# Deformable sampling in a four-layer kernel: values stored without gaps, two groups per product, the right half picked out afterwards

### Which function is being tuned?

```python
def _dcnv3_core(x, offset, mask):            # B, H, W, C, G = (4, 56, 56, 256, 16), K = 9, GC = 16
    xg = x.reshape(B, H * W, G, GC)
    ...
    for cx, cy in ((x0, y0), (x0 + 1, y0), (x0, y0 + 1), (x0 + 1, y0 + 1)):
        wgt = (1 - jnp.abs(pxf - cx)) * (1 - jnp.abs(pyf - cy))
        valid = ((cx >= 0) & (cx < W) & (cy >= 0) & (cy < H)).astype(x.dtype)
        ...
        v = jnp.take_along_axis(xg, idx, axis=1)
        acc = acc + (wgt * valid)[..., None] * v
    mf = flat(mask)[..., None]
    out = (acc * mf).reshape(B, H * W, K, G, GC).sum(axis=2)
    return out.reshape(B, H, W, C)
...
y = _dcnv3_core(xp, offset, mask)
return y @ w_out + b_out
```

### What does the change do?

`v_sb` holds the 256 channels of a value column side by side, and is no longer cleared; a load takes whole rows of 256. A product takes 64 rows, 32 channels (two groups) and the band entries of both groups, 64 x 112: each half of its result is right for one group and is the wrong mix for the other. `y_ps` keeps both results (t = 0, 1) with the two channel blocks next to each other in each pixel. ScalarE multiplies the first by a column of ones and zeros per partition, and VectorE adds the second times the opposite column (`join`, for column g - 1, after `centre`). `yT` is laid out with the channel block innermost. `mask` has 8 buffers in place of 4.

```diff
-        v_sb = sb("v", [P, RING, GROUPS, 2 * GC])
+        v_sb = sb("v", [P, RING, C])
+        sides = sb("sides", [P, 2])
...
-        mask = sb("mask", [PIX, 4, KG])
+        mask = sb("mask", [PIX, COLS, KG])
...
-        yT = sb("yT", [P, 2, KC, PIX])
+        yT = sb("yT", [P, 2, PIX, KC])
...
+        def half_of(q, t):
+
+            return y_ps[:, q % 2, :, t * KC * SIDE:(t + 1) * KC * SIDE]
+
+        def turned(q):
+
+            return yT[:, q % 2].rearrange("p (b y) c -> p b (y c)", b=2)
...
             def load_v(h, c, slot):
                 for b in range(2):
                     first = (((c + h * WIDE) * 2 + b) * WIDE) * C
-                    sp.dma_start(v_sb[b * APART:(b + 1) * APART, slot, :, 0:GC],
-                                 bass.AP(xp.tensor, first, [[C, APART], [GC, GROUPS], [1, GC]])).then_inc(v_ready[slot], 16)
+                    sp.dma_start(v_sb[b * APART:(b + 1) * APART, slot], bass.AP(xp.tensor, first, [[C, APART], [1, C]]))\
+                        .then_inc(v_ready[slot], 16)
 
...
-            pool.memset(v_sb[:], 0.0).then_inc(emptied, 1)
...
-                wait(v, approved, g - 3)
-                v.tensor_tensor(mask[:, q % 4].rearrange("p (k g) -> p k g", g=GROUPS),
+                wait(v, approved, g - COLS + 1)
...
+            def join(g, q):
+                v.wait_ge(y_halved, g + 1)
+                v.scalar_tensor_tensor(out=turned(q), in0=half_of(q, 1), scalar=sides[:, 1:2], in1=turned(q), op0=ALU.mult,
+                                       op1=ALU.add).then_inc(y_taken, 1)
...
                     do(peak, 3)
+                    do(centre, 3)
+                    do(join, -1)
                     do(scale, -4)
-                    do(centre, 3)
                     do(add_x, -4)
...
                 act.wait_ge(y_made, g + 1)
 
                 wait(act, o_made, g - 1)
-                act.activation(yT[:, q % 2].rearrange("p c (b y) -> p b c y", b=2),
-                               y_ps[:, q % 2, :, 0:KC * SIDE].rearrange("p b (c y) -> p b c y", c=KC), ACT.Copy).then_inc(y_taken, 1)
+                act.activation(turned(q), half_of(q, 0), ACT.Identity, scale=sides[:, 0:1]).then_inc(y_halved, 1)
...
                 for c in range(KC):
-                    ins = pe.matmul(o_ps[0:PIX, q % 2, 0:C], yT[:, q % 2, c], wo_sb[:, c], start=(c == 0), stop=(c == KC - 1))
+                    ins = pe.matmul(o_ps[0:PIX, q % 2, 0:C], yT[:, q % 2, :, c], wo_sb[:, c], start=(c == 0), stop=(c == KC - 1))
                 ins.then_inc(o_made, 1)
 
-            v_cols = v_sb[:].rearrange("p s g e -> p s (g e)")
-
             def column(g, q, c):
 
-                for odd in range(2):
-                    for dx in range(SPAN):
-                        for b in range(2):
-                            for s in range(P // (2 * GC)):
-                                group = c * (GROUPS // KC) + 2 * s + odd
-                                at = (2 * group - odd) * GC
-                                rows = slice(b * APART, b * APART + WIDE)
-                                ins = pe.matmul(y_ps[2 * GC * s:2 * GC * (s + 1), q % 2, b, c * SIDE:(c + 1) * SIDE],
-                                                v_cols[rows, (q + dx) % RING, at:at + 2 * GC],
-                                                band[rows, q % 2, :, dx * GROUPS + group],
-                                                start=(c == 0 and odd == 0 and dx == 0), stop=(odd == 1 and dx == SPAN - 1),
-                                                skip_group_check=True)
+                for dx in range(SPAN):
+                    for b in range(2):
+                        rows = slice(b * APART, (b + 1) * APART)
+                        for s in range(P // (2 * GC)):
+                            group = c * (GROUPS // KC) + 2 * s
+                            at = dx * GROUPS + group
+                            to = y_ps[2 * GC * s:2 * GC * (s + 1), q % 2, b, 0:2 * KC * SIDE].rearrange("p (t y c) -> p c t y", t=2, c=KC)
+                            ins = pe.matmul(to[:, c],
+                                            v_sb[rows, (q + dx) % RING, group * GC:(group + 2) * GC],
+                                            band[rows, q % 2, :, at:at + 2].rearrange("p y g -> p g y"),
+                                            start=(c == 0 and dx == 0), stop=(dx == SPAN - 1), skip_group_check=True)
                 return ins
...
+    given["halves"] = np.tile(np.repeat(np.eye(2, dtype=np.float32), GC, axis=0), (P // (2 * GC), 1))
```

More of the change, by code:

```diff
@@ L546, in places, with dcn_sample @@
     return np.concatenate([own, np.broadcast_to(rest, (PIX, rest.size))], 1).astype(np.float32)
-def dcn_sample(nc, xp, om, reach, sheets, far_y, x, out, w_out, b_out, gain, bias, factor, ident, place, limit=float(REACH)):
+def dcn_sample(nc, xp, om, reach, sheets, far_y, x, out, w_out, b_out, gain, bias, factor, ident, place, halves, limit=float(REACH)):
     xv = x.rearrange("(h r g j) c -> h g r (j c)", h=2, r=PIX, g=CHUNKS)
@@ L643, in dcn_sample @@
         approved = sem("approved")
+        y_halved = sem("y_halved")
         y_taken = sem("y_taken")
@@ L655, in dcn_sample @@
         g_dma = sem("g_dma")
-        WLOADS = 8
+        WLOADS = 9
         BANDS = len(list(pieces()))
@@ L775, in _ @@
                              (gain_bc[:], row_bc(gain, PIX)), (bias_bc[:], row_bc(bias, PIX)), (fac_bc[:], row_bc(factor, PIX)),
-                             (reach_sb[:], reach), (place_sb[:], place)):
+                             (reach_sb[:], reach), (place_sb[:], place), (sides[:], halves)):
                 sp.dma_start(dst, src).then_inc(w_ready, 16)
@@ L779, in _ @@
                 load_om(g, g)
-            sp.wait_ge(emptied, 2)
+            sp.wait_ge(emptied, 1)
             spread_out(0, 0)
@@ L873, in general @@
                 for c in range(4):
-                    then(pool.tensor_tensor(g_w[:, c], g_w[:, c], mask[:, q % 4], ALU.mult))
+                    then(pool.tensor_tensor(g_w[:, c], g_w[:, c], mask[:, q], ALU.mult))
                 then(pool.tensor_scalar(g_low[:, 0], g_low[:, 0], float(h * WIDE + 1), float(2 * WIDE), ALU.add, ALU.mult))
@@ L911, in general @@
                         for p0 in range(0, P, PIECE):
-                            pool.dma_start(yT[p0:p0 + PIECE, q % 2, c], bass.AP(far_y.tensor, c * P + p0, [[1, PIECE], [C, PIX]]))\
+                            pool.dma_start(yT[p0:p0 + PIECE, q % 2, :, c], bass.AP(far_y.tensor, c * P + p0, [[1, PIECE], [C, PIX]]))\
                                 .then_inc(g_dma, 16)
@@ L948, in centre @@
                 v.wait_ge(maxed, g + 1)
-                wait(v, approved, g - 3)
-                v.tensor_tensor(mask[:, q % 4].rearrange("p (k g) -> p k g", g=GROUPS),
+                wait(v, approved, g - COLS + 1)
+                v.tensor_tensor(mask[:, q].rearrange("p (k g) -> p k g", g=GROUPS),
                                 om_sb[:, q % 4, 2 * KG:OM].rearrange("p (k g) -> p k g", g=GROUPS), spread(most_g[:], TAPS),
@@ L956, in sum_up @@
                 v.wait_ge(exped, g + 1)
-                v.tensor_reduce(total[:], mask[:, q % 4].rearrange("p (k g) -> p g k", g=GROUPS), AX.X, ALU.add).then_inc(summed, 1)
+                v.tensor_reduce(total[:], mask[:, q].rearrange("p (k g) -> p g k", g=GROUPS), AX.X, ALU.add).then_inc(summed, 1)
             def invert(g, q):
@@ L965, in divide @@
                 v.wait_ge(inverted, g + 1)
-                dst = mask[:, q % 4].rearrange("p (k g) -> p k g", g=GROUPS)
+                dst = mask[:, q].rearrange("p (k g) -> p k g", g=GROUPS)
                 v.tensor_tensor(dst, dst, spread(total[:], TAPS), ALU.mult).then_inc(masked, 1)
@@ L973, in weigh @@
                 wait(v, built, (g - 1) * TAPS)
-                v.tensor_tensor(hatm[:, q % 2], hat[:, q % 2, :, KG:2 * KG], spread(mask[:, q % 4], SH), ALU.mult)\
+                v.tensor_tensor(hatm[:, q % 2], hat[:, q % 2, :, KG:2 * KG], spread(mask[:, q], SH), ALU.mult)\
                     .then_inc(weighted, 1)
@@ L1064, in _ @@
             walk(body)(v)
+            join(NCOL - 1, COLS - 1)
             for g in range(NCOL - 4, NCOL):
@@ L1091, in exp @@
                 act.wait_ge(centred, g + 1)
-                act.activation(mask[:, q % 4], mask[:, q % 4], ACT.Exp).then_inc(exped, 1)
+                act.activation(mask[:, q], mask[:, q], ACT.Exp).then_inc(exped, 1)
             def clear(g):
@@ L3183, in network @@
               l0["b_om"], ident)
-    dcn_sample(nc, xp, om, reach, sheets, far_y, x, one, l0["w_out"], l0["b_out"], l0["ln1_g"], l0["ln1_b"], l0["gamma1"], ident, a["places"])
+    dcn_sample(nc, xp, om, reach, sheets, far_y, x, one, l0["w_out"], l0["b_out"], l0["ln1_g"], l0["ln1_b"], l0["gamma1"], ident, a["places"], a["halves"])
     mlp(nc, "m0", one, two, l0["w_fc1"], l0["b_fc1"], l0["w_fc2"], l0["b_fc2"], ident, EPS,
```

### What does the profiler show before the change?

How to read it: one execution, slowest core, us unless ns; L and a number is a source line. 1 busy time by engine, 2 the same in 40 slices (tenths; PEclk the granted TensorE clock), 3 DMA queues, 4 the chain that set the end, 5 groups by cost and what they waited for, 6 DMA issues and landing times. The chain is left out here.

```text
span 7952.2 us, 229960 instructions
## 1 busy us (share of the span) xinstructions
PE 5574.4 (70%) x91858; PEld 4449.7 (56%) x91858; DVE 4618.3 (58%) x9755; ACT 3087.9 (39%) x6093; POOL 2065.4 (26%) x1847
## 2 busy tenths in 40 slices
PE   5763444444445465777776998845888888886999
PEld 3442333333333343444445997633777777775999
DVE  5774555555555556555554665312666666665666
ACT  2332323223233211555553222201666666664222
POOL 2554545555545422100110111000111111111111
PEclk7875656666656588999998999877999999998999
DMA  3226767777667622000001111355000000001111
GB/s 98 85 71 93 108 108 108 112 109 108 106 104 111 107 76 79 25 22 22 24 24 36 42 42 40 53 104 109 14 15 15 15 15 16 15 15 27 43 42 38
DMA packets 654080, 476.48 MB, mean 60 GB/s; under 512 B 487044, under 2 KB 608553, under 8 KB 643003
## 3 DMA queue, kind: packets, MB, share of 16 engines
q1 hardware_dynamic: 653307, 466.06, 30.2%
HBM read 297.07 MB, written 181.69 MB: 60 GB/s over the span
## 5 line engine op out<-in xcount | busy, mean ns | idle before, releaser
L1158 PE MATMUL sa_y_ps<-sa_band,sa_v 62*32 62x56 f32 x50176 | 805.2, 280 | 1161.1 <-issue 782.2
L1158 PEld LDWEIGHTS sa_y_ps<-sa_band,sa_v 62*32 62x32 f32 x50176 | 689.2, 132 | 1309.1 <-issue 1307.3
L812 POOL TENSOR_TENSOR sa_part<-sa_hat,sa_hatm 112x400 f32<-112x400 f32 x1008 | 1053.3, 1082 | 1001.2 <-DVE sa_hatm L974 1001.2
L985 DVE TENSOR_TENSOR sa_wt_ps<-sa_wt_ps,sa_part 112x400 f32<-112x400 f32 x1008 | 580.9, 576 | 587.6 <-ACT sa_wt_ps L1097 567.8
L1112 ACT ACTIVATE sa_yT<-sa_y_ps 128x224 f32<-128x224 f32 x112 | 40.1, 358 | 1483.4 <-PE sa_y_ps L1158 1483.4
L1548 ACT ACTIVATE m_hT<-m_hp,m_b 128x448 f32<-128x448 f32 x504 | 320.4, 636 | 751.9 <-PE m_hp L102 542.2
L100 PE MATMUL m_yp<-m_w_high,m_h_high 128*112 128x256 f32 x1792 | 506.7, 283 | 0.0
L102 PE MATMUL m_yp<-m_w_high,m_h_low 128*112 128x256 f32 x1792 | 502.9, 281 | 0.0
L101 PE MATMUL m_yp<-m_w_low,m_h_high 128*112 128x256 f32 x1792 | 502.7, 281 | 0.0
L100 PE MATMUL sp_g_ps<-sp_x_high,sp_wq_high 128*128 128x260 f32 x1176 | 403.2, 343 | 122.6 <-ACT sp_kB L2936 107.2
L2779 POOL TENSOR_TENSOR sp_rstd<-sp_mv,sp_half 128x1 f32<-128x1 f32 x98 | 54.0, 551 | 1290.4 <-DVE sp_mv L2829 1290.4
(11 more groups left out here) (249 smaller groups left out, 14209.9 us busy)
## 6 DMA issues: line engine op xcount, KB each, us to landing
sa_band<-sheets SPq DMA_DIRECT2D x448, 154.0 KB
sheets<-sa_wt SPq DMA_DIRECT2D x224, 171.5 KB
sa_band<-sheets SPq DMA_DIRECT2D x224, 112.0 KB
m_xt<-one SPq DMA_DIRECT2D x56, 448.0 KB
two<-m_yo SPq DMA_DIRECT2D x56, 448.0 KB
sa_band<-sheets SPq DMA_DIRECT2D x224, 98.0 KB
om<-fr_oms SPq DMA_DIRECT2D x14, 1512.0 KB, 6.9
sa_om<-om SPq DMA_DIRECT2D x112, 189.0 KB, 6.9
```

The source lines that it names most:

```text
L812: pool.tensor_tensor(part[:, two, k].rearrange("p s (t g) -> p s t g", g=GROUPS), gx.to_broadcast(shape), gy.to_broadcast(shape), ALU.mult ...
L985: v.tensor_tensor(patch(k), patch(k), part[:, q % 2, k], ALU.add).then_inc(tapped, 1)
L1158: ins = pe.matmul(y_ps[2 * GC * s:2 * GC * (s + 1), q % 2, b, c * SIDE:(c + 1) * SIDE], v_cols[rows, (q + dx) % RING, at:at + 2 * GC], ban ...
```

### How long did it take before?

| what | value |
|---|---|
| measured, median of 3 | 7958.25 us |
| profiled execution | 7953.78 us, span 7952.2 us |
| sampling products, first and last start | 705.0 and 2807.3 us |
| copy of the last column's sums by ScalarE | starts at 2807.6 us |
| records of sampling products (L1158) | 50176, 448 a column, PE busy 805.2 us |
| PE idle before them | 1161.1 us, of it "issue" 782.2 us |
| from 1500 to 2000 us: PE, VectorE, ScalarE, GpSimd busy | 234.84, 275.62, 154.30, 261.53 us |
| the same stretch: granted clock, DMA share | 0.64, 0.70 |
| eviction of weights (L1104), clearing (L1097), mean | 0.82, 0.83 us |
| copy of the sums to `yT` (L1112), mean | 358 ns |

### What did the forecast say?

The prediction took VectorE's 12.2 us loop as the bound, with PE and the queues at 12 us; with some 2 us of stores it expected 14.4 us a column, 4.4 less, times 112 is 490 us: 7470 us, range 7330 to 7650.

### Did it help?

New time over old: 0.9422, so faster.

The changed kernel took 7496.37 us, the median of 4 runs (7493.23 to 7499.47); the kernel before took 7956.89 us in its own. The ratio is 0.9422, with a 95% interval from 0.9406 to 0.9438: faster by 5.8%, or 460 us. The forecast was 7470 us, with a range from 7330 to 7650.

The account below looks back on a forecast made before the run.

Parts of the forecast that it names:

- 4.4 us a column: Sampling stage: a column was to take 14.4 us in place of 18.8, times 112 columns 490 us less.
- Stores: SyncE's queue in the sampling stage: output stores in the same queue would still cost some 2 us a column.
- The step that was mis-sized on PE: PE, sampling: half the products make four instruction gaps of 2.3 us two, minus 4 us; PE's 15 us becomes 11.
- The step that was mis-sized on the queue: SyncE's queue: values in 1 KB rows need some 4 us less; column end to second next start goes from 17 to 13.
- The form of the sum: Loop through PE and the queues: period is half of queue way plus PE time, (17 + 15)/2 = 16, then (13 + 11)/2 = 12 us.
- The second loop: VectorE's nine taps, then 0.82 us of eviction and 0.83 us of clearing: 12.2 us, setting the pace after the change.
- The feared other side: PE's products writing every second PSUM word: records slow from 15 to 60 ns, 19.4 us a column, 8020 us; slower 0.03.

### Why was the prediction right in time and wrong in its parts?

**The main cause.** The kernel became 5.8% faster because the sampling stage has half as many products, and PE (TensorE) had been held by the supply of its instructions. A column had 448 records; after each 128 of them PE waited for more. The timeline of PE in the kernel before, two full bursts one after the other:

```profile
1512.06 1.91 PE L1158 MATMUL sa_y_ps<-sa_band,sa_v 62*32 62x56 f32 x128 [1.86 <-issue]
1516.36 2.13 PE L1158 MATMUL sa_y_ps<-sa_band,sa_v 62*32 62x56 f32 x127 [2.39 <-issue]
```

From the start of a full burst (126 to 128 records of sampling alone) to the start of the next it took 4.2 us in the mean of 170 bursts before the change, which last 1.9 us; 4.2 with the product split again, where they last 2.5; and 4.1 with most columns left out, where most last 1.7. That is 3.5 x 4.2 = 14.7 us a column, and PE was held for 15.4 (a column's period less the wait for values). With 224 records it is held for 7.0 us, and its waits for instructions before sampling products are 8 us in the whole stage in place of 782. Two runs show the cause: with the products split in two again and everything else as changed, the kernel took 7907 us (ratio 0.9921); with the same number of products and 73% of the streamed columns left out, 7874 us. The arithmetic weighed next to nothing; the count of instructions was what mattered. How much it is worth depends on the loads: 5.0% with values loaded in rows, some 4.0% with values in 64-byte pieces (7648 us). The deeper `mask` and the new order on VectorE were not tried by themselves; the run with the split product has both and is only 0.8% faster than the kernel before.

**The time.** 7470 us was forecast and 7496 measured; 4.4 us a column were to be saved, and 4.0 were. Stores were to cost some 2 us a column. Of the 111 periods between two columns of the changed kernel 84 are shorter than 16 us, 12.8 in the mean, and 27 last 19 us or more, 21.2 in the mean: there the store, with 6.6 us of issue, stands ahead of the band in the queue. The long ones add 2.1 us to the mean. That term was right. The rest of the forecast was luck in part: it was the time of a loop through VectorE and ScalarE, 12.2 us, which is near the 12.8 us of a short column but does not set most of them, as shown below.

**The step that was mis-sized on PE.** The prediction let the waits for instructions halve with the products, from four of 2.3 us to two a column, and summed PE to 11 us. They all but vanished, and PE was held for 7.0 us. There were less of them to begin with, too: 782.2/112 = 7.0 us a column before the change, not 4 x 2.3 = 9.2 (and the wait of 2.46 us that the prediction put behind the burst of 1.98 us stood behind another; that one was followed by 2.05). With the projection a column now has 228 records, 1.8 blocks of 128, which take 7.5 us to supply at 4.2 us a block, and a column lasts at least 11 us, so the instructions arrive while PE waits for data. A supply rate has to be compared with the period, not counted as gaps.

**The step that was mis-sized on the queue.** The way from the end of one column to the start of the second after it was to shrink from 17 to 13 us, because values in rows of 1 KB land some 4 us sooner. It was 18.1 us in the column that was read. The values landed 1.6 us sooner (5.3 us after their issue in place of 6.9, medians from 1000 to 2000 us), and from their issue to PE's start it took 6.9 us in place of 8.4 in the columns read; but the sheets (a column's weights on their way through DRAM, which are read back as the band), issued now while band, values and offsets of the column ahead are still moving, took 5.6 us until the band could be read, in place of 3.2.

**The form of the sum.** The prediction took the period as half of that way plus PE's time. This was no model. The way was read from an end to the second next start, and that is two periods less PE's time by construction; it fits before (17 + 15)/2 = 16 and after (18.1 + 7.2)/2 = 12.6 and explains neither. The two errors, 4 us too much on one term and 5 too little on the other, cancelled, which is luck. Where the sum fails was shown by making PE's part 1.1 us a column longer (two more products of the projection): if the way were a fixed length the sum would ask for 62 us, and 25 came. The way gave way: its wait for the sheets got shorter. When the queue's part was made longer, with 189 KB more a column, the kernel took 64 us more, about half of the 120 to 170 us that those bytes were estimated to add to the queue's work, which is what the halved sum says. So the sum fits for the one part and not for the other.

**What sets the pace now.** The second loop, VectorE's nine additions to the weights (the taps) with their eviction and clearing on ScalarE, was named at 12.2 us as the one that binds (its three terms add up to 12.05). In most columns it does not: with 0.84 us a column more on VectorE the kernel took 11 us more, not 94. It lies just under the pace, though: ScalarE waited for the taps in 22 of 66 columns of the changed kernel, 18.8 us in all, and with the offsets' loads nearly taken out the kernel gained only 22 us (36 by the ratios). The DMA queue counts most: 189 KB a column more cost 64 us, and values in 64-byte pieces with the products as changed cost 1.7% (7648 us), while with the product split again all of the change but its number of products was worth 0.8%. In a column without a store the DMA engines were busy for 94% of the time from 1308 to 1319 us and then 7% for 2 us, until the landed sheets let the next band go. The view of busy time in stretches (us, busy time of PE, PEld, VectorE, ScalarE, GpSimd, then granted clock, DMA share, GB/s), changed kernel:

```profile
1308.00:1319.00 11.00, 5.59 (x184) 4.24 (x174) 9.18 (x20) 5.74 (x10) 9.32 (x9) 0.81 0.94 159
1319.00:1321.00 2.00, 2.00 (x97) 2.00 (x88) 1.85 (x6) 0.12 (x1) 0.82 (x2) 0.50 0.07 18
```

So a column without a store is mostly a full queue plus one wait for the sheets. No single resource gives back all that is taken from it, and how the two long columns in eight would react to another place for the store was not tried.

**The feared other side.** The prediction's strongest case against itself was that if the results written to every second word of PSUM had slowed a record from 15 to 60 ns, the kernel would have taken 8020 us. They did not: a record of 112 columns took 27 ns (112 in 3.01 us), one of 56 columns written in the same way 20 ns (128 in 2.54 us, median), and one of 56 columns side by side, before, 15 ns (128 in 1.93 us, median). The 56-column records of the run with the split product also read 64 rows in place of 62, so the strided write is the likely reason for the difference but was not tried by itself. With the supply of instructions as the bound it was hidden.

### What carries over to other kernels?

Where PE shows "issue" waits after equal numbers of records, count instructions and not columns: one product over twice the columns can be the better one even if half of its result is thrown away (here PE was held for 7.0 us a column in place of 15.4), and the sorting out afterwards (0.45 us on ScalarE, 0.44 on VectorE) is cheap. When a way is measured from the end of one round to a later start of the same loop, it already holds the waiting, and a sum with it proves nothing; lengthen each part by itself to see which one counts. After the main bound is gone, packet time in a queue that was half hidden before begins to show.

### What did the runs show of the hardware?

- PE's instructions come in blocks. Queue q8 moved 8.18 MB in 499 packets before, 16384 bytes each, and 4.96 MB in 303 packets after: 196 packets fewer for 50176 instructions fewer, 256 each. 128 records of products and 128 of weight loads make a block. From the start of a full burst to that of the next it took 3.3 to 6.8 us, 4.2 in the mean, with bursts of 1.9 us as well as of 2.5.
- In the trace of the kernel before each burst follows a packet of q8. After the start of a full burst the next packet started 1.3 us later in the median (at least 1.1 us in 9 of 10), it took 1.4 us, and PE began the next burst 1.4 us after it had landed (1.2 to 1.7 in 9 of 10). This looks like blocks that are fetched one after the other; which packet holds which block the trace does not say. The supply was also slower while the DMA engines were loaded: with the 16 engines busy for less than 30% of the time the next burst began after 3.75 us (median of 60), with 60% or more after 5.1 us (median of 49). That the load is the reason was not tried.
- The Trainium skill, "Runtime: NRT & Kernel Launch", section "Instruction fetch mechanics", gives blocks of 16 KiB or 256 instructions, which the trace agrees with (16384 bytes a packet), and calls the cost of crossing one mostly hidden. Here it was not: waits for instructions before sampling products sum to 782.2 us before the change, and the measurement decides.
- 112 records of 8 columns took 1.62 us, 14.5 ns each, and 112 of 56 columns side by side 1.71 to 1.79 us, 15 to 16 ns each: with products packed in the array by 64 (or 62) rows and 32 columns, seven times fewer columns gained less than a tenth.
- The granted clock of the stage rose from 0.61 to 0.73 (1000 to 1500 us) with fewer and wider products, and was 0.51 from 1000 to 2000 us with narrow ones. The projection followed it: its records took 618 ns in the mean before (clock 0.63 from 1000 to 2000 us), 508 ns in the changed kernel (0.74) and 666 ns with the narrow products (0.51). The kernel's time did not: the run at 0.51 was not slower than the one with the full split product at 0.72.
